# A two-layer graph network on one core: each node tile's last product of the second layer, in one piece or in two

## The chip, the cores and the metric

The kernel runs on one core of one Trainium2 chip. The metric is the time that the device takes for one execution, in microseconds (us); a kernel's time is the median of its runs.

## What is computed

There are 6250 nodes with 256 features and 200000 edges sorted by their target, `dst`; most edges end in low-numbered nodes. Both layers work on a normalised copy of the features.

```python
h = jnp.maximum(_layernorm(x, axis=-1), 0.0)
x = x + _L0_gnn_ref(h, edge_index, ...)   # (1+eps)*h + segment_sum(h[src], dst), then W1, relu, W2
h = jnp.maximum(_layernorm(x, axis=-1), 0.0)
hx = jnp.einsum('ni,rio->rno', h, weight)            # second layer: 8 relations
agg = jax.ops.segment_sum(hx[edge_type, src], dst, num_segments=num_nodes)
x = x + agg * 0.5 ** 0.5 + h_bias + (h @ loop_weight) * 0.5 ** 0.5
```

The kernel changes the order in the second layer: it sums the features h of a target's sources apart for each relation, and multiplies the eight sums of 128 nodes by the eight relation matrices afterwards.

## The kernel before

The kernel is written engine by engine: each engine has its own list of instructions in a fixed order, and semaphores join them. Nothing is planned at run time.

**The second layer in rounds.** Edges come in groups of 1024, eight tiles of 128. Edges of the lowest nodes are treated apart (below); the other 172 groups make rounds 0 to 171, and rounds 172 and 173 have no edges. Every round has eight slots, q = 0 to 7. For each round POOL issues eight indirect DMAs (`gather`, L845), each of which fetches 128 rows of h into a third of the buffer `rows` (three rounds fit, `SLOTS = 3`); round 169 has three. The first gather of round r waits until all the scatter products of round r - 3 are done (`s_bin`), since it overwrites their rows. ACT makes the round's one-hot matrices (L1003, L1007) a round ahead. PE multiplies rows by one-hots (`scatter_typed`, L1946), 16 products of 128x128 in a round, two in a slot. They land in PSUM in "bins" of one to eight tiles: with two tiles a bin, a bin takes two slots. DVE adds each bin to the running sums in SBUF (`add_bin`, L1620). Up to round 106 the bins take turns in two banks, from then on in four, so PE's bin n waits for DVE's addition of bin n - 2, or n - 4.

**The low nodes.** Up to round 104, PE also counts edges of the low nodes (`count`, L1796, four products of 128x392 for a tile), DVE adds the counts to a table after every second tile (`evacuate`, L1429, four additions) and makes the next keys (L1393), and PE multiplies the table by h (`densify`, L1833). Which slot holds how many of these comes from tables of costs (`hot_tables`), the same in both kernels.

**The final of a node tile.** 49 tiles of 128 nodes have one final each, in the rounds of the dictionary `finals`; one in eight early on, one in two from round 121 or so, and then 165, 167, 169, 170 and 172. Those that this text speaks of are in rounds 73, 76, 80, 84, 87, 91, 94, 97, 100 and 104. A final has these steps: PE turns the tile's h (`turn_h1`, two transposes, L1962) in slot 4, or in slot 0 from round `QUIET` = 108 on; ACT copies that to SBUF (`turned`, L1058) in slot 5, or 0; behind slot 7 PE does `final`: two products with `wloop` (L1974) and sixteen with `wrel`, eight relations by two halves (L1986), all into one bank; the last one tells DVE, which adds the rest and scales (`finish`, L1642) in slot 0 of the next round, before its further additions; SP stores the tile. ACT zeroes the sums that were used (L1065, `free_ring`) in slot 1 of the next round.

Each f32 product stands in the trace as two passes, so the sixteen of L1986 are x32 there, and a round's sixteen of L1946 are x32 too.

Of the kernel before, what the change touches and what calls it, by code (L numbers as in the profile page):

```python
# [100 lines left out]
def gnn_program(nc, x, src, dst, edge_type, W1, b1, W2, b2, eps, Wrel, rel_bias, Wloop, out):  # L101
    N, D = x.shape
    E, = src.shape
    R = Wrel.shape[0]
    P = 128
    C = D // P
    KT = 8
# [82 lines left out]
    NR1 = NG - LOW1 - MORE1  # L190
# [59 lines left out]
    for ready, j in sorted((tail_ready(j) if is_tail(j) else hot_ready(j), j) for j in range(NT)):  # L250
        r = ready
# [24 lines left out]
    def noded_by(s):  # L276

        if s < LATE:
            return 0 if s < 0 else min(HT // NN, counted(s - 1) // NN + 2)
        return min((HT + HT1) // NN, counted(s - 1) // NN + 2)  # L280
# [5 lines left out]
    def staged_by(s):  # L286

        return dense_done(s - 1) // DENSE
# [33 lines left out]
    first_bin = [sum(len(some) for some in bins_of[:r]) for r in range(NR1 + 1)]  # L322
# [24 lines left out]
    finals = {}  # L347
# [4 lines left out]
    QUIET = HOT1 + 3  # L352
    final_order = [finals[r] for r in sorted(finals)]
    final_no = {j: n for n, j in enumerate(final_order)}
# [41 lines left out]
    with ExitStack() as ctx:  # L396
# [3 lines left out]
        def sem(name):  # L400
            return ctx.enter_context(nc.semaphore(name))
# [238 lines left out]
        s_fin = sem("s_fin")  # L640
# [249 lines left out]
        def _(act):  # L890
# [48 lines left out]
            def stage_super(i, of):  # L939

                act.wait_ge(s_dense, i + 1)
                if i >= 1:
                    act.wait_ge(s_dturn, i)
                nc.scalar.copy(stage[:], of[:, 0:D]).then_inc(s_staged, 1)
# [123 lines left out]
            for r in range(ROUNDS1):  # L1068
                for q in range(KT):
                    s = LATE + KT * r + q  # L1070
                    for m in range(noded_by(s - 1), noded_by(s)):
                        make_nodes(m)
                    for i in range(staged_by(s - 1), staged_by(s)):
                        stage_super(i, bank[DENSED1])
                    for i in range(NSUP1 - 1):
                        if dense1_at[i] == KT * r + q:
                            for piece in range(4):
                                clear_count(i, piece)
                    if q == (0 if r >= QUIET else 5) and r in finals:
                        turned(final_no[finals[r]], bank[BACK if r >= QUIET else FRONT])  # L1080
                    if q == 0 and r + 1 < NR1:
                        typed_one_hots(r + 1)
                    if q == 1 and r == JOIN:
                        act.wait_ge(s_joined, 1)
                        free_ring(0)
                    if q == 1 and r - 1 in finals and finals[r - 1]:
                        act.wait_ge(s_fin, final_no[finals[r - 1]] + 1)
                        free_ring(finals[r - 1])
# [666 lines left out]
        def _(pe):  # L1755
# [207 lines left out]
                                               ident[:])  # L1963
                last.then_inc(s_turn, 1)

            def final(n, f, done):
                pos = f * P % RING
                pe.wait_ge(s_turned, n + 1)
                if n >= 1:
                    pe.wait_ge(s_out, n)  # L1970
                else:
                    pe.wait_ge(s_late, 48)
                for c in range(C):
                    nc.tensor.matmul(bank[FRONT][:, 0:D], h1t[:, c], wloop[:, c], start=c == 0, stop=False)  # L1974
                if f == 0:
                    pe.wait_ge(s_super, NSUP + NSUP1)
                    pe.wait_ge(s_joined, 1)
                    pe.wait_ge(s_binned, len(type_bins))
                else:
                    pe.wait_ge(s_binned, done)  # L1980
                    if pos == 0:
                        pe.wait_ge(s_edge, f * P // RING)
                for c in range(C):
                    for r in range(R):
                        of = typed_sums[:, c, r, pos:pos + P] if f else front_sums[:, c, r]
                        last = nc.tensor.matmul(bank[FRONT][:, 0:D], of, wrel[:, c, r],  # L1986
                                                start=False, stop=c == C - 1 and r == R - 1)
                last.then_inc(s_fin, 1)

            for r in range(ROUNDS1):  # L1990
                for q in range(KT):
                    s = LATE + KT * r + q
                    if q == (0 if r >= QUIET else 4) and r in finals:
                        turn_h1(final_no[finals[r]], finals[r], bank[BACK if r >= QUIET else FRONT], r >= QUIET)
                    if r < NR1:
                        scatter_typed(r, q)
                    for t in range(counted(s - 1), counted(s)):
                        count(t)
                    for i in range(turned_by(s - 1), turned_by(s)):
                        turn_super(i, bank[DENSED1])  # L2000
                    for d in range(dense_done(s - 1), dense_done(s)):
                        densify(d)
                if r in finals:
                    final(final_no[finals[r]], finals[r], first_bin[min(r, NR1)])

            pe.wait_ge(s_flag, 1)
            fits = pe.value_load(in_windows[0:1, 0:1], min_val=0, max_val=1)
            with pe.If(fits == 0):
# [50 lines left out]
                with pe.Fori(0, NT) as j:  # L2059
                    pe.wait_ge(q_out, j + 1)  # L2060
                    pe.wait_ge(q_agg, j + 1)
                    for c in range(C):
                        last = nc.tensor.transpose(bank[FRONT][:, c * P:(c + 1) * P], agg[:, c], ident[:])
# [24 lines left out]
```

## Time and profile before

| | |
|---|---|
| median of 3 runs | 2851.84 us (2850.49 to 2852.89) |
| profiled execution, its own time | 2849.26 us |
| its span, first to last instruction | 2847.5 us |
| mean granted TensorE clock | 0.92 of full speed |
| busy: PE, POOL, ACT, DVE | 86%, 74%, 51%, 46% |
| second layer | from about 1120 us to the end |

The durations come from the profiled execution, which took 2.58 us less than the median. Times at the start of a row count from the start of the span. Starts of matmuls are those of a pipeline, so a group's duration holds about 0.2 us that overlaps the next one. Rounds don't stand in the trace; they are found by counting finals and gathers.

### The profile page before, as it was taken

To read this page: it belongs to the slowest core of one execution; us is meant where nothing else is said; L and a number is where in the kernel's file an instruction comes from. 1 tells how busy PE (TensorE), PEld (TensorE's weight loads), DVE (VectorE), ACT (ScalarE), POOL (GpSimd) and SP (SyncE) were. 2 spreads that over 40 slices of the span, in tenths; PEclk is the share of its full clock that TensorE was granted. 3 is DMA by queue.
4 is the path that set the end of the run, shared out by engine and by line. 5 is a ranking of instruction groups with operands and counts; after the bars stand their busy time and mean duration, and the time that the engine had idled before them with its cause. 6 is when DMAs were issued, how large, how long until landed. Compare 5 with 4: busy or idle time off the path is not lost.

```text
span 2847.5 us, 47925 instructions
## 1 busy us (share of the span) xinstructions
PE 2440.1 (86%) x15058; PEld 2180.4 (77%) x15058; DVE 1315.2 (46%) x3451; ACT 1443.6 (51%) x3299; POOL 2093.9 (74%) x2168
## 2 busy tenths in 40 slices
PE   2888999999999985778798888898899788788889
PEld 1788889998888874567687777787788777777778
DVE  7866666766677632332322435233422233333332
ACT  7767555555444324545454555545544444444443
POOL 4777777777777777777777777777777777777775
PEclk8578999999999997889899999999999899999989
DMA  8444444444444436433333333333333444344443
GB/s 249 124 117 120 119 122 126 130 127 121 130 129 126 123 105 207 119 107 104 105 107 108 112 109 111 110 106 108 108 107 109 115 117 117 113 117 117 120 117 88
DMA packets 162833, 343.52 MB, mean 121 GB/s; under 512 B 39755, under 2 KB 92937, under 8 KB 162578
## 3 DMA queue, kind: packets, MB, share of 16 engines
q0 software_dynamic: 103296, 281.95, 34.8%
q1 hardware_dynamic: 58604, 56.08, 6.2%
q10 hardware_dynamic: 678, 2.40, 0.3%
q8 instruction: 122, 2.00, 0.3%
q14 instruction: 133, 1.09, 0.1%
HBM read 313.00 MB, written 27.27 MB: 119 GB/s over the span
## 4 chain that ended last, share of the span: by engine, by line
POOL 39%; PE 33%; issue 15%; DVE 6%; ACT 3%; DVEq 2%; DMA 2%; SPq 0%; ACTq 0%
POOL rows L845 39%; PE psum L1946 8%; PE psum L1986 6%; PE psum L1820 5%; PE psum L1833 4%; PE psum L1867 4%; PE psum L1804 1%; DMA rows<-h_rows,src_idx 1%; PE psum L1796 1%; DVE big L1620 1%; PE psum L1974 1%; DVE e_keys L1385 1%; DVEq L1599 1%; ACT big L1049 1%; PE psum L1896 1%
## 5 line engine op out<-in xcount | busy, mean ns | idle before, releaser
L845 POOL DMA_INDIRECT rows<-h_rows,src_idx x2150 | 2062.1, 959 | 694.8 <-issue 642.7
L1946 PE MATMUL psum<-onehot,rows 128*128 128x128 f32 x5484 | 844.1, 300 | 263.2 <-DMA rows<-h_rows,src_idx 203.7
L1946 PEld LDWEIGHTS psum<-onehot,rows 128*128 128x128 f32 x5484 | 793.5, 212 | 343.9 <-DMA rows<-h_rows,src_idx 228.2
L1003 ACT ACTIVATE onehot<-iota_p,typed 128x128 f32<-128x128 f32 x1376 | 420.4, 388 | 445.2 <-PE psum L1946 445.1
L1620 DVE TENSOR_TENSOR big<-big,psum 128x256 f32 x789 | 332.1, 421 | 623.2 <-PE psum L1946 493.4
L1867 PEld LDWEIGHTS psum<-onehot,rows 128*128 128x128 f32 x3116 | 491.6, 210 | 45.5 <-DMA rows<-h_rows,src_idx 15.5
L1867 PE MATMUL psum<-onehot,rows 128*128 128x80 f32 x3116 | 483.6, 284 | 13.0 <-DMA rows<-h_rows,src_idx 12.1
L1820 PE MATMUL psum<-big 128*128 128x256 f32 x1372 | 395.4, 388 | 6.1 <-DVE big L1412 6.1
L1986 PE MATMUL psum<-store,big 128*128 128x256 f32 x1568 | 346.4, 379 | 0.0
L958 ACT ACTIVATE e_node<-e_far,one 128x512 f16<-128x512 f16 x244 | 176.1, 722 | 331.5 <-PE psum L1804 196.6
L1986 PEld LDWEIGHTS psum<-store,big 128*128 128x128 f32 x1568 | 297.9, 190 | 40.5
L952 ACT ACTIVATE e_far<-iota_h,lows 128x128 f16<-128x128 f16 x976 | 310.3, 389 | 5.0 <-DVE keys L1197 1.5
L1412 DVE TENSOR_TENSOR big<-big,psum 128x490 f32 (+3 forms) x383 | 224.2, 585 | 174.7 <-PE psum L1804 114.2
L1804 PE MATMUL psum<-e_keys,e_node 128*128 128x490 f16 (+3 forms) x784 | 252.9, 356 | 46.9 <-DVE e_keys L1385 27.7
L1820 PEld LDWEIGHTS psum<-big 128*128 128x128 f32 x1372 | 253.8, 194 | 25.4 <-DVE big L1412 7.3
L1385 DVE TENSOR_SCALAR e_keys<-iota_h,keys 128x490 f16<-128x490 f16 (+3 forms) x784 | 240.6, 341 | 14.7 <-PE psum L1804 14.1
L1393 DVE TENSOR_SCALAR e_keys<-iota_h,typed 128x1568 f16<-128x1568 f16 x192 | 126.8, 661 | 170.3 <-PE psum L1796 169.4
L1007 ACT ACTIVATE onehot<-onehot,one 128x1024 f32<-128x1024 f32 x172 | 197.5, 1148 | 5.6
L1796 PE MATMUL psum<-e_keys,e_node 128*128 128x392 f16 x768 | 179.9, 361 | 0.0
L1833 PE MATMUL psum<-big 128*128 128x256 f32 x576 | 162.9, 387 | 11.8 <-DVE big L1429 11.8
L1642 DVE SCALAR_TENSOR_TENSOR w<-psum,w 128x256 f32<-128x256 f32 x49 | 20.8, 424 | 313.6 <-PE psum L1986 313.6
L1065 ACT COPY big<-zero 128x2048 f32<-128x2048 f32 x49 | 92.9, 1895 | 143.0 <-PE psum L1986 143.0
(185 smaller groups left out, 1589.4 us busy)
## 6 DMA issues: line engine op xcount, KB each, us to landing
rows<-h_rows,src_idx POOLq DMA_INDIRECT x2150, 2.8
h_rows<-h SPq DMA_DIRECT2D x49, 128.0 KB
rest_rows<-x SPq DMA_DIRECT2D x49, 128.0 KB
w<-rest_rows SPq DMA_DIRECT2D x49, 128.0 KB, 3.0
rows<-in_x_dram SPq DMA_DIRECT2D x12, 512.0 KB, 9.5
h_rows<-big SPq DMA_DIRECT2D x12, 512.0 KB, 5.1
x_in<-in_x_dram SPq DMA_DIRECT2D x48, 128.0 KB
out_dram<-w SPq DMA_DIRECT2D x48, 128.0 KB, 1.9
```

What stands on the lines that cost most here:

```text
L845: pool.indirect_dma_start(out=rows[:, b, k], out_offset=None, in_=table, in_offset=bass.IndirectOffsetOnAxis(ap=of[:, k:k + 1], axis=0),). ...
L952: last = nc.scalar.activation(e_far[:, k], iota_h[:, 0:P], ACT.Square, bias=lows[:, low + k:low + k + 1])
L1003: last = nc.scalar.activation(onehot[:, seq % 2, k], iota_p[:], ACT.Square, bias=typed[:, order1[r], k:k + 1], scale=-1.0)
L1385: nc.vector.tensor_scalar(e_key[:, t % NE, 0:n], iota_h[:, 0:n], keys[:, t:t + 1], None, ALU.is_equal).then_inc(s_made, 1)
L1412: nc.vector.tensor_tensor(cols, cols, bank[COUNT[n % 2]][:, 0:NA * w].rearrange("p (a w) -> p a w", w=w), ALU.add).then_inc(s_evac, 1)
L1620: nc.vector.tensor_tensor(cols, cols, bank[bin_bank[n]][:, 0:C * P].rearrange("p (r w) -> p r w", r=C * R), ALU.add).then_inc(s_binned, 1)
L1804: nc.tensor.matmul(bank[COUNT[n % 2]][:, 0:cols], e_node[:, t // NN % 2, t % NN], e_key[:, t % NE, 0:cols], start=t == a, stop=t == z - 1) ...
L1820: mm = nc.tensor.matmul(bank[DENSED[i % 2]][:, 0:D], cnt[:, i % 2, a], h[:, a], start=a == 0, stop=a == NA - 1)
L1833: mm = nc.tensor.matmul(bank[DENSED1][:, 0:D], cnt1[:, a].rearrange("p r w -> p (r w)"), h1_at[a], start=a == 0, stop=a == NA - 1)
L1867: mm = nc.tensor.matmul(of[:, c * W:(c + 1) * W], rows[:, b, k, c * P:(c + 1) * P], onehot[:, seq % 2, k, 0:W], start=k == 0, stop=k == ti ...
L1946: mm = nc.tensor.matmul(of[:, c * P:(c + 1) * P], rows[:, b, k, c * P:(c + 1) * P], onehot[:, seq % 2, k], start=first_one, stop=last_one)
L1986: last = nc.tensor.matmul(bank[FRONT][:, 0:D], of, wrel[:, c, r], start=False, stop=c == C - 1 and r == R - 1)
```

## The change

`final` is done in two calls in a round. Behind slot 5 it does its waits, the two loop products and the relations 0 to 3 (eight products); behind slot 7 it does the relations 4 to 7 (eight products), with no wait of its own. Both go into the same bank as before, and the second signals `s_fin`. So that the turned tile is there, `turn_h1` moves from slot 4 to slot 2 and ACT's copy from slot 5 to slot 3 in the rounds before 108; from 108 on they stay in slot 0. No instruction is added or dropped, and the orders of DVE, POOL and SP are the same.

```diff
--- before.py
+++ after.py
@@ -1076,7 +1076,7 @@
                         if dense1_at[i] == KT * r + q:
                             for piece in range(4):
                                 clear_count(i, piece)
-                    if q == (0 if r >= QUIET else 5) and r in finals:
+                    if q == (0 if r >= QUIET else 3) and r in finals:
                         turned(final_no[finals[r]], bank[BACK if r >= QUIET else FRONT])
                     if q == 0 and r + 1 < NR1:
                         typed_one_hots(r + 1)
@@ -1963,8 +1963,12 @@
                                                ident[:])
                 last.then_inc(s_turn, 1)
 
-            def final(n, f, done):
+            def final(n, f, done, part):
+
                 pos = f * P % RING
+                if part:
+                    relations(f, pos, range(R // 2, R))
+                    return
                 pe.wait_ge(s_turned, n + 1)
                 if n >= 1:
                     pe.wait_ge(s_out, n)
@@ -1980,17 +1984,21 @@
                     pe.wait_ge(s_binned, done)
                     if pos == 0:
                         pe.wait_ge(s_edge, f * P // RING)
+                relations(f, pos, range(R // 2))
+
+            def relations(f, pos, some):
                 for c in range(C):
-                    for r in range(R):
+                    for r in some:
                         of = typed_sums[:, c, r, pos:pos + P] if f else front_sums[:, c, r]
                         last = nc.tensor.matmul(bank[FRONT][:, 0:D], of, wrel[:, c, r],
                                                 start=False, stop=c == C - 1 and r == R - 1)
-                last.then_inc(s_fin, 1)
+                if R - 1 in some:
+                    last.then_inc(s_fin, 1)
 
             for r in range(ROUNDS1):
                 for q in range(KT):
                     s = LATE + KT * r + q
-                    if q == (0 if r >= QUIET else 4) and r in finals:
+                    if q == (0 if r >= QUIET else 2) and r in finals:
                         turn_h1(final_no[finals[r]], finals[r], bank[BACK if r >= QUIET else FRONT], r >= QUIET)
                     if r < NR1:
                         scatter_typed(r, q)
@@ -2000,8 +2008,8 @@
                         turn_super(i, bank[DENSED1])
                     for d in range(dense_done(s - 1), dense_done(s)):
                         densify(d)
-                if r in finals:
-                    final(final_no[finals[r]], finals[r], first_bin[min(r, NR1)])
+                    if q in (5, KT - 1) and r in finals:
+                        final(final_no[finals[r]], finals[r], first_bin[min(r, NR1)], q == KT - 1)
 
             pe.wait_ge(s_flag, 1)
             fits = pe.value_load(in_windows[0:1, 0:1], min_val=0, max_val=1)
```

PE at round 73, before. (`ident,big` is the turn, `store,bias_r` the loop products, `store,big` the relations, `onehot,rows` the scatter, `e_keys` the counts; `big` alone is the product of the low nodes' table.)

```order
L1946 MATMUL psum<-onehot,rows 128x128 x4
L1962 MATMUL psum<-ident,big 128x128 x2
L1946 MATMUL psum<-onehot,rows 128x128 x6
L1796 MATMUL psum<-e_keys,e_node 128x392 x4
L1946 MATMUL psum<-onehot,rows 128x128 x2
L1974 MATMUL psum<-store,bias_r 128x256 x2
L1986 MATMUL psum<-store,big 128x256 x16
```

The same place now:

```order
L1962 MATMUL psum<-ident,big 128x128 x2
L1946 MATMUL psum<-onehot,rows 128x128 x8
L1978 MATMUL psum<-store,bias_r 128x256 x2
L1993 MATMUL psum<-store,big 128x256 x8
L1946 MATMUL psum<-onehot,rows 128x128 x2
L1796 MATMUL psum<-e_keys,e_node 128x392 x4
L1946 MATMUL psum<-onehot,rows 128x128 x2
L1993 MATMUL psum<-store,big 128x256 x8
```

Four scatter products and one counted tile that stood ahead of the final now stand between its halves.

PE at round 76, before:

```order
L1962 MATMUL psum<-ident,big 128x128 x2
L1946 MATMUL psum<-onehot,rows 128x128 x4
L1796 MATMUL psum<-e_keys,e_node 128x392 x4
L1946 MATMUL psum<-onehot,rows 128x128 x4
L1833 MATMUL psum<-big 128x256 x3
L1974 MATMUL psum<-store,bias_r 128x256 x2
L1986 MATMUL psum<-store,big 128x256 x16
L1946 MATMUL psum<-onehot,rows 128x128 x2
```

And now:

```order
L1962 MATMUL psum<-ident,big 128x128 x2
L1946 MATMUL psum<-onehot,rows 128x128 x4
L1796 MATMUL psum<-e_keys,e_node 128x392 x4
L1946 MATMUL psum<-onehot,rows 128x128 x4
L1796 MATMUL psum<-e_keys,e_node 128x392 x4
L1978 MATMUL psum<-store,bias_r 128x256 x2
L1993 MATMUL psum<-store,big 128x256 x8
L1946 MATMUL psum<-onehot,rows 128x128 x4
L1833 MATMUL psum<-big 128x256 x3
L1993 MATMUL psum<-store,big 128x256 x8
L1946 MATMUL psum<-onehot,rows 128x128 x2
```

The three products with the low nodes' table, which are the first after an evacuation by DVE, stood before the whole final and now stand behind its first half.

PE at the end, from the scatter of round 167 to the final of round 169, before:

```order
L1946 MATMUL psum<-onehot,rows 128x128 x16
L1974 MATMUL psum<-store,bias_r 128x256 x2
L1986 MATMUL psum<-store,big 128x256 x16
L1946 MATMUL psum<-onehot,rows 128x128 x16
L1962 MATMUL psum<-ident,x 128x128 x2
L1946 MATMUL psum<-onehot,rows 128x128 x6
L1974 MATMUL psum<-store,bias_r 128x256 x2
L1986 MATMUL psum<-store,big 128x256 x16
L1962 MATMUL psum<-ident,h 128x128 x2
```

And now:

```order
L1946 MATMUL psum<-onehot,rows 128x128 x12
L1978 MATMUL psum<-store,bias_r 128x256 x2
L1993 MATMUL psum<-store,big 128x256 x8
L1946 MATMUL psum<-onehot,rows 128x128 x4
L1993 MATMUL psum<-store,big 128x256 x8
L1946 MATMUL psum<-onehot,rows 128x128 x16
L1962 MATMUL psum<-ident,x 128x128 x2
L1946 MATMUL psum<-onehot,rows 128x128 x4
L1978 MATMUL psum<-store,bias_r 128x256 x2
L1993 MATMUL psum<-store,big 128x256 x8
L1946 MATMUL psum<-onehot,rows 128x128 x2
L1993 MATMUL psum<-store,big 128x256 x8
```

Round 169, with three tiles, has four of its six scatter products ahead of the first half and two behind it.

## Rows read from the trace of the kernel before

**Rows 1.** The page: busy time by engine, the chain by engine, the gathers' group.

```profile
PE 2440.1 (86%) x15058; PEld 2180.4 (77%) x15058; DVE 1315.2 (46%) x3451; ACT 1443.6 (51%) x3299; POOL 2093.9 (74%) x2168
...
POOL 39%; PE 33%; issue 15%; DVE 6%; ACT 3%; DVEq 2%; DMA 2%; SPq 0%; ACTq 0%
...
L845 POOL DMA_INDIRECT rows<-h_rows,src_idx x2150 | 2062.1, 959 | 694.8 <-issue 642.7
```

**Rows 2.** Busy time of PE, PEld, DVE, ACT, POOL (us, instructions), then granted clock, DMA share, GB/s.

```profile
1800.00:2150.00 350.00, 314.36 (x1941) 280.27 (x1940) 121.46 (x263) 175.43 (x369) 251.82 (x265) 0.98 0.37 108
```

**Rows 3.** POOL's timeline: the first and the last of seven gathers that waited for PE.

```profile
1894.36 0.94 POOL L845 DMA_INDIRECT rows<-h_rows,src_idx  x1 [4.30 <-PE psum L1946]
...
2149.96 0.94 POOL L845 DMA_INDIRECT rows<-h_rows,src_idx  x1 [4.21 <-PE psum L1946]
```

**Rows 4.** PE's waits, 1800 to 2150 us: total us, times, longest.

```profile
PE psum L1946 <- DVE big L1620: 23.5, 15, 2.0
PE psum L1833 <- DVE big L1429: 6.5, 4, 2.1
PE psum L1844 <- ACT stage L944: 5.7, 3, 3.4
```

**Rows 5.** PE's waits, 2200 to 2790 us.

```profile
PE psum L1946 <- DMA rows<-h_rows,src_idx: 81.1, 31, 4.8
```

**Rows 6.** Timeline of round 73: start us, us, engine, line, what, idle before it.

```profile
1837.24 2.45 ACT L1003 ACTIVATE onehot<-iota_p,typed 128x128 f32<-128x128 f32 x8 [3.43 <-PE psum L1946]
...
1839.72 1.15 ACT L1007 ACTIVATE onehot<-onehot,one 128x1024 f32<-128x1024 f32 x1
...
1839.83 2.06 DVE L1429 TENSOR_TENSOR big<-big,psum 128x392 f32 x4 [0.42 <-PE psum L1796]
...
1840.78 0.35 ACT L1058 COPY bias_r<-psum 128x256 f32<-128x256 f32 x1
...
1842.44 0.96 DVE L1620 TENSOR_TENSOR big<-big,psum 128x256 f32 x2
...
1842.90 0.71 PE L1946 MATMUL psum<-onehot,rows 128*128 128x128 f32 x4 [1.47 <-DVE big L1620]
```

**Rows 7.** PE's timeline round the final of round 76.

```profile
1877.30 1.56 PE L1833 MATMUL psum<-big 128*128 128x256 f32 x6 [1.56 <-DVE big L1429]
...
1879.56 7.07 PE L1986 MATMUL psum<-store,big 128*128 128x256 f32 x32
...
1886.47 0.61 PE L1946 MATMUL psum<-onehot,rows 128*128 128x128 f32 x4
```

**Rows 8.** The timeline at the end of round 100, PE and POOL.

```profile
2134.30 1.03 PE L1974 MATMUL psum<-store,bias_r 128*128 128x256 f32 x4
...
2136.05 0.95 POOL L845 DMA_INDIRECT rows<-h_rows,src_idx  x1 [0.30 <-issue]
```

**Rows 9.** The timeline of the end, rounds 167 to 172.

```profile
2791.64 5.46 PE L1946 MATMUL psum<-onehot,rows 128*128 128x128 f32 x32 [1.92 <-DVE big L1620]
...
2796.94 1.03 PE L1974 MATMUL psum<-store,bias_r 128*128 128x256 f32 x4
...
2803.79 0.95 POOL L845 DMA_INDIRECT rows<-h_rows,src_idx  x1 [0.30 <-issue]
...
2811.70 0.42 DVE L1620 TENSOR_TENSOR big<-big,psum 128x256 f32 x1 [0.42 <-DVE big L1620]
...
2822.55 0.95 POOL L845 DMA_INDIRECT rows<-h_rows,src_idx  x1 [0.30 <-issue]
...
2831.22 3.73 PE L1946 MATMUL psum<-onehot,rows 128*128 128x128 f32 x32
...
2843.71 0.42 DVE L1642 SCALAR_TENSOR_TENSOR w<-psum,w 128x256 f32<-128x256 f32 x1 [8.02 <-PE psum L1986]
```

**Rows 10.** Busy time and granted clock in two short stretches.

```profile
1870.70:1873.90 3.20, 3.20 (x15) 2.56 (x14) 1.44 (x3) 0.37 (x1) 2.52 (x3) 0.50 0.42 123
...
2792.30:2795.50 3.20, 3.20 (x17) 3.20 (x16) 1.48 (x5) 1.32 (x2) 2.35 (x3) 0.50 0.32 90
```

## The prediction

> **What bounds the kernel now.** I read the page first, then the waits of each engine by stretch, then the timeline where a wait changes hands. The page gives two engines that take turns: POOL with the gathers holds 39% of the chain that ended last, PE 33%, and PE is busy for 86% of the span [rows 1]. A gather costs 0.95 us and 0.30 us of issue [rows 8], so a round of eight cannot take less than 10.0 us. The reader is to see where that pace breaks. In the second layer POOL waits for PE for over 0.5 us only seven times, first at 1894.36 us, last at 2149.96 us [rows 3]; the seven are 4.30, 0.94, 2.51, 2.83, 2.49, 2.63 and 4.21 us, 19.9 us in all, each ahead of the first gather of the round four behind a round with a final (80, 84, 88, 91, 98, 101, 104). Over 1800 to 2150 us POOL is busy for 251.8 of 350 us where 10 us a round would give 266, and PE for 314.4 [rows 2]. In that stretch PE waits for no rows: its waits are for DVE's additions (23.5 us), for DVE's evacuations (6.5 us) and for ACT's staging (5.7 us) [rows 4]. So from about 1800 to 2150 us the kernel runs at PE's pace. Before and behind it POOL leads: from 2200 to 2790 us PE waits 31 times for rows, 81.1 us [rows 5]. At the very end PE leads once more: it takes up round 167 at 2791.64 us when its rows land, and from there on has a backlog, as round 171's last gather starts at 2822.55 us while its scatter starts at 2831.22 us [rows 9].
>
> Hence a PE wait that goes counts fully between 1800 and 2150 us and behind 2791 us, and nothing elsewhere. A delay counts nothing where it stays under POOL's lead.
>
> **The work.** Nothing is added. A final takes 0.86 us for its loop products (1.03 less the overlap) and 6.91 us for its sixteen relations (1879.56 to 1886.47) [rows 7]. So the first part is 0.86 + 3.46 = 4.3 us and the second 3.5 us, the same sum as before. What the split can do is to lay 4.3 us of work that needs nothing from DVE two slots earlier, in front of products that wait for DVE.
>
> **Where it covers a wait.** In round 73 DVE starts the evacuation at 1839.83 us (2.06 us), makes a key, and reaches the additions at 1842.44 us; PE's slot 6 waits for them, 1.47 us [rows 6]. The first part now stands ahead of slot 6 and is three times as long as the wait, so **1.5 us** goes. In round 76 the first table product, in slot 7, waits 1.56 us for the evacuation [rows 7]; the count that ends that bin is in slot 5, ahead of the first part, so the 4.3 us cover the 2.0 us of evacuation: **1.6 us**. I went through the other finals of the stretch by the order of slots. In 80, 87, 97 and 100 no evacuation falls in the round. In 84 and 94 it comes in slot 1 and the waiting product in slots 2 to 4, too early; in 91 it comes in slot 4 and the wait would be in the next round's slot 0, which either arrangement covers. Evacuations of the next round's slots 0 and 1 stay behind `finish`, which waits for the second part, ended no sooner than now. Two waits out of some 20: 3.0 us.
>
> **Does it reach the end?** POOL's seven waits each end with the scatter of the round behind a final, which lies behind both parts and so comes 3.0 us earlier. The first shrinks from 4.30 to 1.3 us and is still a wait; behind it POOL and PE are both 3.0 us early, so the other six stay about as long as they are. Thus 3.0 us is handed to POOL at round 104 and carried by it to the rows of round 167.
>
> **The moved release.** The scatter of the final's own round now ends 4.3 us later, and the gather three rounds on waits for it. In round 100 the scatter ended by 2134.30 us and that gather, round 103's first, went at 2136.05 us [rows 8]: 1.75 us of room for 4.3, so POOL waits about 2.5 us anew there. All 3.0 us earlier: 2134.3 - 3.0 + 4.3 = 2135.6, and 10.0 us of gathers make 2145.6, while the first gather of round 104 waits for PE until 2149.96 - 3.0 = 2146.9 us anyway. So it costs nothing, with 1.3 us to spare. The same holds at 90, 97 and 100, with shorter waits. Outside the stretch the room is larger; the tightest is at round 170, where the scatter of 167 ends by 2796.94 and the gather goes at 2803.79 us [rows 9]: 6.8 against 4.3 us. If this cover were gone each would cost up to 2.5 us.
>
> **The earlier turn.** PE waits for ACT's copy at the first part. In round 73 that copy starts at 1840.78 us, right behind the one-hots, and is done at 1841.13 us; PE reaches the new place at 1842.90 - 1.47 = 1841.4 us or a little before [rows 6]. It fits by a hair there; in rounds with table products PE arrives some 2 us later. From 108 on nothing moves. Cost 0, with 0 to 0.2 us at 73.
>
> **The end.** Round 167's scatter takes 5.46 us [rows 9] against 3.7 for 32 passes at full clock; the stretch inside it is at a granted clock of 0.50 [rows 10], so most of the excess is the clock, which the split leaves. With the full clock DVE's pace of 0.85 us an addition would be the brake and the first part would free 0.7 us. Between 0 and 0.7 I take 0.4. In round 169 the relations need round 168's additions, the last of which starts at 2811.70 us [rows 9]; the first part would come there some 0.3 us before it ends, while it saves as much behind it: 0, within 0.2. Rounds 170 and 172 have no wait to cover. Sum of the end: 0.3 us.
>
> **The sum:** 1.5 + 1.6 + 0.3 = 3.3 us (rounded), 0.12%. The profiled execution took 2849.26 us and would take 2846.0; it lies 2.6 us under the median of 2851.84, so the median forecast is **2848.5 us**. A measurement of this kernel tells about 0.2%, 5.7 us, from no change: I expect a true but unprovable gain.
>
> **Rivals.**
> 1. *The clock.* Short stretches of low clock follow the longer waits: 1870.7 to 1873.9 us stands at 0.50, and PE is busy throughout it [rows 10]. There are four such in the bound stretch, 16 us together, which at half speed (1.2 for 2.4 GHz) cost up to 8 us. If new positions of the waits rid PE of two, another 3.2 us goes: 2845.3 us. For it: the waits that go are of the kind that precedes them. Against: the waits of 1.9 to 2.0 us, ahead of most of these stretches, are in other rounds and stay. 16%. The Trainium skill ("TensorE: Matmul & The Clock Gate", "HAM oscillation — how this bites in real kernels") puts the penalty at the throttled time times one minus 1.2/2.4, that is half of it; by it two stretches of 3.2 us would give the same 3.2 us.
> 2. *The gain is eaten.* POOL's new wait of 2.5 us at round 103 is harmless only while PE is later still at 104. If PE gets there earlier than I think, or gathers take more than 1.25 us, POOL's lead is gone and up to 2.5 of the 3.3 us are given back; or the two waits move on to the next evacuation, as PE arrives at it earlier, and all is given back. 2851.0 to 2851.8 us. For it: such a wait stands behind nearly every evacuation, 15 of them [rows 4]. Against: the evacuation after next starts only once PE's own counts are done, so it moves with PE. 16%.
> 3. *Slower: the copy is late.* In the final rounds 73 to 100, eight of them, ACT does 2.45 + 1.15 = 3.6 us of one-hots at the round's start, before the copy [rows 6]. If its order there makes each first part wait, 4.3 us of work stands behind ACT eight times. PE needs about 3 us to the end of slot 5 with scatter alone (24 passes at 3.73 / 32 us, and the turn) [rows 9], ACT 4.1 with the copy and more where it starts late; at 1.5 us a round that is 12 us: 2848.5 + 12 = 2860 us. It turns slower from 1.1 us each on. Against it: counts and table products fill these rounds, and round 73, the barest, shows the copy in time. 6%.
> 4. *Nothing else:* what I forecast, 62%.
>
> **Numbers.** Cases 2 and 4 lie within 0.2%; case 1 and a tail of 4 give faster. The range takes in case 1 at its lower end and case 2 with 1 us for the scatter of the runs: 2845.0 to 2853.0 us. Faster 0.18, same 0.75, slower 0.07.
>
> **What would show it.** In the new profile the waits of 1.47 and 1.56 us in rounds 73 and 76 are gone, no wait for ACT's copy stands at the first part, POOL's seven long waits become shorter, with new ones of 0 to 2.5 us at rounds 90, 97, 100 and 103, and the last gather starts 3 us earlier than 2822.55. I am wrong if PE waits for the copy, if round 104's first gather isn't about 3 us earlier, or if the number of low-clock stretches before it changes.

## The result

Over 22 runs of each kernel, the changed one took 2844.09 us in the median (2834.84 to 2852.4) and the one before 2847.64 us (2842.36 to 2852.89). The ratio is 0.9984 with a 95% interval of 0.9977 to 0.9992, so it saves 4.6 us (2.3 to 6.5); the two medians themselves lie 3.55 us apart. The interval leaves out no change at all, where the prediction had expected a gain too small to prove. The forecast was 3.3 us; the time itself lies 0.9 us below the stated range, whose middle was built on three runs of the kernel before with a median of 2851.84 us, 4.2 us above that of the 22.

The profiled execution of the changed kernel took 2837.87 us, span 2836.1 us. That is 11.4 us less than the span before, and its last gather starts 12.2 us earlier (2810.33 for 2822.55 us), but only part of either is the change. Up to the first gather of round 70 nothing in the gathers' order differs, yet it went at 1784.64 us instead of 1789.51; the gathers' own durations vary that much between executions. The part to compare is from that gather to the first one of round 104. I call it **the stretch**. It took 360.45 us before and 353.20 us now. Busy time of the engines in it, before first, then now (us, instructions; then granted clock, DMA share, GB/s):

```profile
1789.51:2149.96 360.45, 323.26 (x1997) 288.53 (x1998) 123.07 (x267) 179.31 (x379) 259.83 (x273) 0.98 0.37 108
```

```profile
1784.64:2137.84 353.20, 320.72 (x1997) 287.15 (x1997) 123.18 (x267) 178.45 (x379) 260.31 (x272) 0.98 0.39 110
```

The reader is to see two differences in PE's first column. With the same 1997 instructions PE is busy for 2.5 us less: in the traces its clock is low for 13.7 us of the stretch where it was 17.1. And it is idle for 353.20 - 320.72 = 32.5 us where it was 37.2. So 7.2 us = 4.7 us less idle + 2.5 us less busy. Not all of it belongs to the change, as **Is it chance?** below shows.

The waits of PE in the stretch now, against [rows 4] (total us, times, longest):

```profile
PE psum L1946 <- DVE big L1620: 19.5, 13, 2.0
PE psum L1844 <- ACT stage L944: 6.8, 3, 3.4
PE psum L1833 <- DVE big L1429: 4.7, 3, 2.1
```

One wait for an evacuation (L1429, round 76) and two for additions (L1620, 1.47 us in round 73 and 0.80 us in round 82) are gone. The waits for ACT's staging grew by 1.1 us, all of it in round 81, right ahead of the one of 0.80 us. Another wait for an addition shrank from 1.49 to 0.43 us in round 72, ahead of anything that the change moves in the stretch. Round 73 in the timeline of the changed kernel, against [rows 6]:

```profile
1833.77 2.07 DVE L1429 TENSOR_TENSOR big<-big,psum 128x392 f32 x4 [0.42 <-PE psum L1796]
1834.72 0.35 ACT L1058 COPY bias_r<-psum 128x256 f32<-128x256 f32 x1
1835.20 1.05 PE L1978 MATMUL psum<-store,bias_r 128*128 128x256 f32 x4
...
1836.09 3.62 PE L1993 MATMUL psum<-store,big 128*128 128x256 f32 x16
1836.32 0.96 DVE L1620 TENSOR_TENSOR big<-big,psum 128x256 f32 x2
1839.55 0.61 PE L1946 MATMUL psum<-onehot,rows 128*128 128x128 f32 x4
```

Most of the evacuation, the key and the two additions run beside the first part, and the scatter of slot 6 follows at 1839.55 us with no idle time. The copy is done at 1835.07 us, and the loop products start at 1835.20 without a wait. Round 76, against [rows 7]:

```profile
1861.66 1.16 PE L1946 MATMUL psum<-onehot,rows 128*128 128x128 f32 x8 [1.50 <-DVE big L1620]
...
1864.88 1.03 PE L1978 MATMUL psum<-store,bias_r 128*128 128x256 f32 x4
1865.74 3.62 PE L1993 MATMUL psum<-store,big 128*128 128x256 f32 x16
1869.19 1.05 PE L1946 MATMUL psum<-onehot,rows 128*128 128x128 f32 x8
1870.08 1.46 PE L1833 MATMUL psum<-big 128*128 128x256 f32 x6
1871.38 3.62 PE L1993 MATMUL psum<-store,big 128*128 128x256 f32 x16
```

The 1.56 us ahead of L1833 is gone. In the same round another wait, at its slot 2, is 1.50 us; before it was 1.94 us, and the stretch of low clock of [rows 10] came right behind it. Now the same place is at full clock, as the first row of the windows below shows (the second is a low stretch that both kernels have, in rounds 72 and 73):

```profile
1861.70:1865.00 3.30, 3.30 (x25) 2.87 (x26) 2.36 (x5) 1.47 (x3) 2.69 (x3) 1.00 0.38 98
1819.10:1825.70 6.60, 5.54 (x23) 4.68 (x24) 4.15 (x9) 4.08 (x11) 5.08 (x6) 0.51 0.38 105
```

POOL waits as forecast at new places. Its timeline at the first gathers of rounds 103 and 104, against [rows 3]:

```profile
2126.07 0.94 POOL L845 DMA_INDIRECT rows<-h_rows,src_idx  x1 [2.43 <-PE psum L1946]
...
2137.84 0.94 POOL L845 DMA_INDIRECT rows<-h_rows,src_idx  x1 [2.09 <-PE psum L1946]
```

The wait of 2.43 us at round 103 is new (2.5 forecast) and the one at 104 shrank from 4.21 to 2.09. The first of the old waits, 4.30 us at round 80, did not shrink to 1.3 us but is gone, as is that of 0.94 us at 84. There are eight waits over 0.5 us now, at 88, 90, 91, 98, 100, 101, 103 and 104, 12.5 us in all for 19.9.

### The profile page after: what moved, and what is told of

Read it like the earlier page. It is cut to its first block, busy times and chain, and to the rows that moved or that the text cites. A ratio compares the mean times of both kernels' runs of the same rounds, so it can differ in the third digit from the quotient of the medians.

```text
span 2836.1 us, 47925 instructions
## 1 busy us (share of the span) xinstructions
PE 2429.6 (86%) x15058; PEld 2177.4 (77%) x15058; DVE 1313.9 (46%) x3451; ACT 1438.9 (51%) x3299; POOL 2090.4 (74%) x2168
## 4 chain that ended last, share of the span: by engine, by line
POOL 39%; PE 33%; issue 15%; DVE 5%; ACT 4%; DMA 2%; DVEq 2%; SPq 0%; ACTq 0%
POOL rows L845 39%; PE psum L1946 8%; PE psum L1993 6%; PE psum L1820 5%; PE psum L1833 5%; PE psum L1867 4%; DMA rows<-h_rows,src_idx 2%; PE psum L1804 2%; PE psum L1796 1%; ACT big L1049 1%; PE psum L1978 1%; DVE e_keys L1385 1%; DVE big L1412 1%; PE psum L1896 1%; PE psum L1889 1%
## 5 line engine op out<-in xcount | busy, mean ns | idle before, releaser
L1620 DVE TENSOR_TENSOR big<-big,psum 128x256 f32 x789 | 332.3, 421 | 781.1 <-PE psum L1946 669.3
L1993 PE MATMUL psum<-store,big 128*128 128x256 f32 x1568 | 356.0, 380 | 0.1
L1833 PE MATMUL psum<-big 128*128 128x256 f32 x576 | 162.9, 387 | 8.7 <-DVE big L1429 8.7
L1429 DVE TENSOR_TENSOR big<-big,psum 128x392 f32 x244 | 122.2, 568 | 69.7 <-PE psum L1796 55.8
L1804 PEld LDWEIGHTS psum<-e_keys,e_node 128*128 128x128 f16 x784 | 107.3, 141 | 61.4 <-DVE e_keys L1385 25.3
```

What stands on the lines that cost most here:

```text
L1620: nc.vector.tensor_tensor(cols, cols, bank[bin_bank[n]][:, 0:C * P].rearrange("p (r w) -> p r w", r=C * R), ALU.add).then_inc(s_binned, 1)
L1804: nc.tensor.matmul(bank[COUNT[n % 2]][:, 0:cols], e_node[:, t // NN % 2, t % NN], e_key[:, t % NE, 0:cols], start=t == a, stop=t == z - 1) ...
L1833: mm = nc.tensor.matmul(bank[DENSED1][:, 0:D], cnt1[:, a].rearrange("p r w -> p (r w)"), h1_at[a], start=a == 0, stop=a == NA - 1)
```

## The experiments

All kernels are edits of the changed one. The table gives each ratio to the kernel before with its interval, and from each kernel's own profile the stretch, PE's busy time in it, and the difference, PE's idle time. The stretch is the sharper measure, since whole times scatter by over 10 us. The experiments ran in four groups on different chips, each with the kernel before beside them, whose median was 2846.6 to 2852.5 us, so the ratios are to be compared and not the medians.

| kernel | ratio (95%) | stretch us | PE busy | PE idle |
|---|---|---|---|---|
| before | 1 | 360.45 | 323.3 | 37.2 |
| before_again | | 360.53 | 323.1 | 37.4 |
| turn_only | 0.9991 (0.9979 to 1.0003) | 357.83 | 322.5 | 35.3 |
| but_73_76 | 0.9992 (0.9980 to 1.0004) | 356.88 | 319.9 | 37.0 |
| only_73_76 | 0.9976 (0.9964 to 0.9989) | 353.27 | 320.9 | 32.4 |
| the change | 0.9984 (0.9977 to 0.9992) | 353.20 | 320.7 | 32.5 |
| after_again | | 353.23 | 319.2 | 34.1 |
| copy_late | 0.9988 (0.9977 to 0.9999) | 353.87 | 320.9 | 32.9 |
| whole_at_5 | 1.0016 (1.0003 to 1.0029) | 363.72 | 325.5 | 38.2 |
| finish_2 | 0.9974 (0.9964 to 0.9985) | 352.86 | 320.6 | 32.2 |
| placed | 0.9962 (0.9947 to 0.9977) | 348.95 | 321.4 | 27.6 |
| useful_only | 0.9962 (0.9948 to 0.9976) | 346.07 | 318.5 | 27.6 |
| carried | 0.9948 (0.9933 to 0.9964) | 344.37 | 319.4 | 24.9 |
| carried_five | 0.9958 (0.9943 to 0.9973) | 346.92 | 318.6 | 28.4 |

**The change taken apart.** The first three kernels replace the test that calls `final`; `places` are the slots of its two parts: `(7, 7)` always in turn_only, as shown, `(5, 7) if r in (73, 76) else (7, 7)` in only_73_76, and `(7, 7) if r in (73, 76) else (5, 7)` in but_73_76.

```diff
-                    if q in (5, KT - 1) and r in finals:
-                        final(..., q == KT - 1)
+                    if r in finals:
+                        places = (7, 7)
+                        if q == places[0]: final(..., False)
+                        if q == places[1]: final(..., True)
```

turn_only, expected:

> The turn in slot 2 and the copy in slot 3 as in the change, but the final in one piece behind slot 7. Theory (two covered waits make the gain): the moves alone do nothing, 0 us within 1 us of the kernel before; the waits of about 1.5 us in rounds 73 (slot 6) and 76 (first table product) stand as before, and POOL's seven long waits sum to about 20 us. Rival (the earlier turn and copy free something): over 2 us faster, with the wait in round 73 or 76 shorter.

The stretch is 2.6 us shorter than before, but not by the rival's cause: the wait at the first table product of round 76 stands at 1.55 us and that of round 73 at 1.46 us, as the theory had it. Of the 2.6 us, 1.3 are there at the end of round 72 (see the table under **Is it chance?**). Then the wait at slot 2 of round 76 is down from 1.94 to 1.73 us, and no low clock follows it:

```profile
1872.20 1.16 PE L1946 MATMUL psum<-onehot,rows 128*128 128x128 f32 x8 [1.73 <-DVE big L1620]
...
1873.86 1.05 PE L1946 MATMUL psum<-onehot,rows 128*128 128x128 f32 x8
...
1878.02 1.56 PE L1833 MATMUL psum<-big 128*128 128x256 f32 x6 [1.55 <-DVE big L1429]
```

The eight passes of the second row take 1.05 us; with the low clock of the kernel before they took 1.90 us. Round 76 gives 1.8 us by this, and a longer low stretch later takes some back: in all, PE's clock is low for 17.1 us of the stretch, as before. In the whole time, -2.6 us with an interval from -6.0 to +0.9, nothing is shown.

only_73_76, expected:

> The final is split in rounds 73 and 76 alone, whole behind slot 7 in the 47 others. Theory: this is 3.0 of the change's gain, so 3 to 3.5 us under the kernel before and within 1 us of the changed kernel; both waits gone; no new POOL wait at rounds 90, 97, 100, 103. Rival (the gain comes from the many other splits or from the end): under 1 us of gain.

The theory holds, with more than the 3 to 3.5 us that it said: 353.27 us, the change's stretch to 0.1 us, from two split finals of 49. Against turn_only it is 4.6 us: 2.9 us of idle time, where I had forecast 3.0 for the two waits, and 1.7 us of busy time, with the clock low for 13.7 us in place of 17.1. The whole time is 6.8 us under the kernel before (3.1 to 10.2); these runs don't tell it from that of the change.

but_73_76, expected:

> The final is split everywhere except in rounds 73 and 76. Theory: 0 to 0.7 us faster than the kernel before, all of it at the end; POOL waits anew by up to 2.5 us at rounds 90, 97, 100 and 103 and less at the next first gather, with the first gather of 104 no earlier relative to that of 70. Rival (other splits carry the gain): 3 us or more faster. Rival (late release costs): over 1 us slower.

With the other 47 finals split and these two whole, PE's idle time is 37.0 us, that of the kernel before. The other splits cover no wait, and the late release costs none in sum. The stretch is nevertheless 3.6 us shorter, 3.4 us of it in busy time: 319.9 for 323.3 us with one instruction more. That is the clock again, low for 10.2 us in place of 17.1, and it missed my 0 to 0.7 us.

**Is it chance?** The two kernels once more, one profile each. Expected of before_again:

> The kernel before once more, for a second profile. From the first gather of round 70 to that of 104 it took 360.5 us in the first profile, with four stretches of low clock, one of them right behind the 1.94 us wait in round 76. Theory (that low stretch belongs to this kernel): 360 to 361 us again, with a low stretch at round 76. Rival (the place of the low stretches is chance): 357.5 to 359 us, no low stretch there, as in the kernel with the early turn alone.

The stretch is 360.53 us, and behind the wait of 1.94 us in round 76 stands the low clock again:

```profile
1868.60:1871.80 3.20, 3.20 (x15) 2.51 (x14) 1.30 (x3) 0.45 (x2) 2.59 (x3) 0.52 0.41 120
```

Expected of after_again:

> The changed kernel once more. From the first gather of round 70 to that of 104 it took 353.2 us. Theory: 353 to 354.5 us again, with POOL's new waits at rounds 90, 100 and 103. Rival (chance of the clock): 355 us or more.

353.23 us, from other parts: PE busy 1.6 us less than in the first profile, idle 1.6 us more, the clock low for 10.2 us in place of 13.7, and POOL's new wait at round 90 is missing. That the two sums agree to 0.1 us is luck, as the way there shows. The table has the time from the first gather of round 70 to the end of the scatter of some rounds, and to the first gather of 104, in us, and for the other profiles the difference from the kernel before:

| | 72 | 75 | 77 | 83 | 85 | 93 | gather 104 |
|---|---|---|---|---|---|---|---|
| before | 47.7 | 77.3 | 104.6 | 162.4 | 188.0 | 268.3 | 360.45 |
| before_again | 0.0 | 0.1 | 0.1 | 0.1 | 0.0 | 0.1 | 0.1 |
| turn_only | -1.3 | -1.3 | -3.1 | -3.2 | -3.3 | -2.4 | -2.6 |
| but_73_76 | 0.0 | 0.0 | -1.9 | -3.5 | -3.4 | -3.3 | -3.6 |
| only_73_76 | -1.3 | -3.0 | -6.9 | -7.0 | -5.3 | -6.9 | -7.2 |
| the change | -1.2 | -2.9 | -6.8 | -7.0 | -5.3 | -7.0 | -7.2 |
| after_again | 0.0 | -1.7 | -5.6 | -7.2 | -7.0 | -7.0 | -7.2 |

In both profiles of the change 1.7 us are gained in rounds 73 to 75 and 3.9 us in rounds 76 and 77: 5.6 us where the two waits and the low stretch of round 76 lie. The other 1.6 us come at places that differ. In the first profile 1.2 us are there at the end of round 72, where PE's order is the same in both kernels. PE waits 3.41 us for ACT there, and the clock was low already at the end of that wait; in the kernel before, and in after_again, it fell over a microsecond behind it. From the wait to the same later product it is 11.39 us before and 10.25 us in the change:

```profile
1824.66 0.44 PE L1844 MATMUL psum<-ident,stage 128*128 128x128 f32 x2 [3.41 <-ACT stage L944]
...
1836.05 1.16 PE L1946 MATMUL psum<-onehot,rows 128*128 128x128 f32 x8 [1.61 <-DVE big L1620]
```

```profile
1819.74 0.69 PE L1844 MATMUL psum<-ident,stage 128*128 128x128 f32 x2 [3.41 <-ACT stage L944]
...
1829.99 1.16 PE L1946 MATMUL psum<-onehot,rows 128*128 128x128 f32 x8 [1.72 <-DVE big L1620]
```

So part of the difference between two profiles is chance, 1 to 2 us at a place. The low stretch in round 76 stood in both profiles of the kernel before and in none of the twelve others, in which the wait ahead of it was 1.50 to 1.76 us. In whole_at_5 a low clock stands two rounds earlier, right behind a wait of 2.11 us in round 74, where it was 1.74 and 1.75 us at full clock in both profiles of the kernel before. But the length of the wait alone doesn't decide it. The same product of round 85 has the same wait in both profiles of the change; in the first its six passes run at the low clock, in the second at the full one:

```profile
1958.35 2.60 PE L1833 MATMUL psum<-big 128*128 128x256 f32 x6 [2.06 <-DVE big L1429]
```

```profile
1962.77 1.56 PE L1833 MATMUL psum<-big 128*128 128x256 f32 x6 [2.06 <-DVE big L1429]
```

That the shorter wait keeps the clock up in round 76 is therefore likely, by two profiles against twelve, and not shown.

**The late release.** whole_at_5 has `places = (5, 5)`: both parts behind slot 5. Expected:

> As the change, but both parts behind slot 5, nothing behind slot 7. The two waits stay covered, but the scatter of a final's round ends 7.8 us later than before, and only one round of 8.3 us then stands between it and the end of the next round's scatter, against 10.0 us of gathers. Theory (the late release is harmless only while PE's next round plus the second part last longer than a round of gathers): POOL waits at the third round behind a final in all of 80, 84, 87, 91, 94, 97 and 100, and about 1.7 us are lost at each that lies in the bound stretch, so 4 to 9 us slower than the change, 0 to 5 us slower than before. Rival (release has no cost): equal to the change within 1 us.

It is 4.6 us slower than before (0.9 to 8.3), 10.5 us longer in the stretch than the change against 4 to 9 forecast, though both waits stay covered. POOL now waits for PE at the third round behind a final (79, 83, 90, 94, 97, 100 and 103, but not 87), by 5.88 us at 103, and by 4.08 us at 84:

```profile
2143.20 0.94 POOL L845 DMA_INDIRECT rows<-h_rows,src_idx  x1 [5.88 <-PE psum L1946]
```

But PE's idle time names a second part that the theory didn't have. In round 81, PE waits for ACT's staging of a low-node sum, since ACT gets to it only after the next one-hots, which wait for the end of the scatter of round 80, and after the zeroings that stand behind them in its order. In its timeline:

```profile
1933.21 0.69 PE L1844 MATMUL psum<-ident,stage 128*128 128x128 f32 x2 [5.21 <-ACT stage L944]
```

The same wait is 0.63 us before, 1.75 us in the change and 0.63 us again in useful_only, where round 80's final is whole. So it follows the release: 0, 4.3 and 7.8 us later give 0.63, 1.75 and 5.21 us. Of the 10.5 us, 5.7 are idle time and 4.8 busy, the latter with 2008 instructions for 1997 and the clock low for 20.5 us in place of 13.7; how they split over the two causes wasn't tried.

**The copy.** copy_late has the turn in slot 4 and the copy in slot 5, as before, with the first part behind slot 5. Expected:

> As the change, but the turn in slot 4 and the copy in slot 5 as before, with the first part behind slot 5. Theory of the third rival of the prediction: the first part waits for the copy, in final rounds below 108, 0.3 to 1 us each where ACT is free (turn 0.4 us, copy 0.37 us, two semaphores, against one or two slots of PE work), some 4 us over the bound stretch, so the gain of the change is mostly gone: within 1.5 us of the kernel before. Rival (the early turn was needless): within 1 us of the change, no wait at the loop products over 0.2 us.

The rival held. The stretch is 0.7 us longer than the change's and idle time 0.5 us, and in the stretch no loop product waits over 0.2 us; ahead of it one waits 0.69 us for the copy, at 1658.0 us. In the stretch slots 4 and 5 give ACT enough time for its 0.37 us.

**Where more waits can be covered.** finish_2 moves DVE's `finish` alone:

```diff
-                    if q == 0 and r - 1 in finals:
+                    if q == 2 and r - 1 in finals:
                         finish(final_no[finals[r - 1]])
```

> The change with DVE's finish in slot 2 of the next round in place of slot 0, nothing else. In the changed kernel the evacuation in slot 0 of round 85 stands behind a finish that waits for the second part, and PE's first table product then waits 2.06 us. Theory: that wait goes (the second part, 3.5 us, covers the evacuation), 1.5 to 2 us over the bound stretch less than the change (353.2 us from the first gather of round 70 to that of 104, so 351.2 to 351.8). Rival (the later finish delays the next final or the output): no shorter, or longer at the end by over 1 us.

The wait of 2.06 us in round 85 is gone, as its PE timeline shows:

```profile
1953.21 3.62 PE L1993 MATMUL psum<-store,big 128*128 128x256 f32 x16
1956.66 1.05 PE L1946 MATMUL psum<-onehot,rows 128*128 128x128 f32 x8
1957.56 1.46 PE L1833 MATMUL psum<-big 128*128 128x256 f32 x6
```

Up to the first gather of round 91 the kernel is 1.7 us ahead of after_again (212.1 for 213.8 us from round 70), but at 98 only 0.4 us (286.6 for 287.0), and the stretch ends at 352.86. In between a stretch of low clock lies where after_again has none. It ends at 0.4 us under the change where 1.5 to 2 were forecast. That the wait goes is shown; that the clock took the gain back rests on one profile of each.

placed adds turn and copy in slot 0 and `places = {84: (3, 7), 94: (1, 7)}.get(r, (5, 7))`. Expected:

> Built on the change: turn and copy in slot 0 of every round, the first part behind slot 3 in round 84 and behind slot 1 in round 94 (behind slot 5 elsewhere), and DVE's finish in slot 2 of the next round in place of slot 0, so that an evacuation in slot 0 or 1 no longer waits for the second part. Theory: the waits of 1.5 us (round 84, slot 4), 1.1 us (round 94, slot 2) and 2.1 us (round 85, first table product) go too, 4.7 us more than the change, 8 us under the kernel before, as long as POOL's waits (12 to 20 us) leave room. Rival (POOL is the bound once PE is 3 us faster): no faster than the change, with POOL's waits gone at 88 and 98. Rival (the copy in slot 0 delays the one-hots by 0.6 us in each round with a final and that reaches PE): slower than the change.

348.95 us, 4.3 us under the change against 4.7 forecast, and 10.8 us under the kernel before (6.5 to 15.1) in the whole time. Idle time is 27.6 for 32.5 us, 4.9 us less, and busy time 0.6 us more.

useful_only is placed with `(7, 7)` in all rounds but 73, 76, 84 and 94:

> As placed (turn and copy in slot 0, finish in slot 2), but the final is split only in rounds 73 and 76 (behind slot 5), 84 (slot 3) and 94 (slot 1); whole behind slot 7 in the other 45 rounds. Theory (only splits that cover a wait pay): the bound stretch as short as in placed, 348.5 to 349.5 us, POOL's waits at rounds 100 and 103 gone (their sum instead at 101 and 104), whole time equal to placed within 1 us. Rival (the many splits help too): 1 us or more longer than placed in the stretch.

Idle time is the same 27.6 us, so the 45 other splits cover nothing. The stretch is 2.9 us shorter all the same, below the 348.5 to 349.5 forecast, and PE's busy time is 2.9 us less: the clock, low for 10.2 us in place of 17.1. The whole times can't be told apart.

carried is placed with the second part of two finals in the next round:

```diff
+    CARRIED = {73: 3, 91: 5}
...
+                    if q == CARRIED.get(r - 1):
+                        final(final_no[finals[r - 1]], finals[r - 1], 0, True)
...
-                        if q == places[1]:
+                        if q == places[1] and r not in CARRIED:
```

and `finish` and `free_ring` a slot behind it.

> As placed, and the second part of the finals of rounds 73 and 91 is carried into the next round, behind its slots 3 and 5, ahead of the products that wait 1.75 us (round 74, slot 4) and 1.9 us (round 92, slot 6) for an evacuation; their finish and the zeroing of the sums follow a slot later. Theory: both waits go, so the bound stretch is up to 3.6 us shorter than in placed (345.3 to 347 us), as far as POOL's lead leaves it: POOL's waits still sum to 8 us there. Rival (POOL is the bound by then): no shorter than placed, 348 to 349 us, with POOL's waits under 5 us. Rival (the late zeroing holds up DVE's additions): longer, with a wait for L1065 on DVE.

The stretch is 344.37 us, 4.6 us under placed and 16.1 us under the kernel before; the waits in rounds 74 and 92 are gone. At most 3.6 us were forecast for them; idle time fell by 2.7 us and busy time, with the clock low for 13.7 us in place of 17.1, by 1.9. PE's waits in it (its lines are numbered one higher):

```profile
PE psum L1947 <- DVE big L1621: 15.0, 10, 1.7
PE psum L1845 <- ACT stage L945: 6.8, 3, 3.4
PE psum L1947 <- DMA rows<-h_rows,src_idx: 1.6, 1, 1.6
PE psum L1834 <- DVE big L1430: 1.6, 1, 1.6
```

At 0.9948 it has the lowest ratio of this study, 14.8 us under the kernel before (10.2 to 19.1). carried_five splits only 73, 76, 84, 91 and 94:

> As carried, but the final is in two parts only in rounds 73, 76, 84, 91 and 94; whole behind slot 7 in the other 44. From the first gather of round 70 to that of 104, carried took 344.4 us with 13.7 us at low clock, useful_only 346.1 us. Theory (only covered waits and the clock make the difference; the ledger says 313.5 us, plus PE's waits, plus half of the time at low clock, within 1 us): 342.5 to 345 us, whole time equal to carried within its interval. Rival (the other splits helped in carried): 346 us or more.

Missed: 346.92 us. Its waits say why:

```profile
PE psum L1947 <- DVE big L1621: 16.2, 11, 1.9
PE psum L1845 <- ACT stage L945: 5.7, 3, 3.4
PE psum L1947 <- DMA rows<-h_rows,src_idx: 5.0, 3, 2.7
```

PE waited for rows three times, 5.0 us for 1.6. POOL had become the bound in places, and in this execution its gathers were slower: from round 80 to 84 they took 40.4 us for 40.0, with no wait among them. Whether the other splits help carried isn't settled; the whole times' intervals overlap.

## Why the prediction was right in its mechanism and wrong in its number

Two steps failed: the base, three runs whose median was taken to lie within 1 us of the true one, and the clock, which was held fixed.

- **What bounds the stretch.** Right. Every change of PE's time in it, from -16.1 to +3.3 us, reached the end: the last gather came 672.5 to 673.0 us behind the first gather of round 104 in nearly all profiles (674.5 and 674.8 in carried_five and whole_at_5).
- **The two waits, 3.0 us.** Right: both gone, 2.9 us of idle time between turn_only and only_73_76, which have the same start up to round 72. That the other finals of the stretch cover nothing is right too, by but_73_76's idle time.
- **The earlier turn, "cost 0".** It costs nothing, but the wait at slot 2 of round 76 fell from 1.94 to 1.73 us with it. It was 1.73 us with the split and the late turn too (copy_late), and 1.50 and 1.52 us in the two profiles of the change, which has both. The prediction had no term for this.
- **The clock.** The forecast kept it fixed and held two vanished low stretches, the first rival, at 16% with 3.2 us. Busy time fell by 2.5 us in the first profile and 3.9 in the second, with the same instructions. Where the kernel before had four low stretches, the change had three and then two, so the prediction's own sign of being wrong, another number of them, came true. The reason against the rival, that the waits of 1.9 to 2.0 us "are in other rounds and stay", is the step that failed: the one in round 76 did not stay, and round 76 gave 1.8 and 1.9 us in turn_only and but_73_76, where it is not split. The other low stretches come and go between executions of one kernel, which the forecast left out too. By the Trainium skill ("TensorE: Matmul & The Clock Gate", "HAM oscillation — how this bites in real kernels") the penalty is half of the throttled time. The traces agree: between turn_only and only_73_76 the time at low clock fell from 17.1 to 13.7 us, half of which is 1.7, and the busy time fell by 1.7 us.
- **The moved release.** Right in place and size at round 103 (2.43 for 2.5 us), and free there; the new wait at 90 stands in one profile of two, and at 97 there is none. It has a price that I didn't name, 1.1 us at ACT's staging in round 81, of which 0.80 us come back, as the wait behind it is gone. POOL's old waits didn't stay about as long: 19.9 us became 12.5, since PE was 7.2 us earlier and not 3.0.
- **The end, 0.3 us.** Not seen. From the last gather to the end of the span it took 24.9 us in both profiles of the kernel before, and 25.7 and 24.9 now. Round 169 gave nothing, as forecast; round 167 is at a low clock in the first profile of the change as well (5.49 us for 24 passes).
- **The sum.** 3.3 us forecast. In the stretch it was 7.2 us: idle time 4.7 or 3.3, the rest busy time. In the whole time, 4.6 us (2.3 to 6.5). The 5.6 us that lie in rounds 73 to 77 in both profiles are inside that interval; the 1.6 us that lie elsewhere may be chance. So the forecast came near the whole time's gain with a term missing: the two waits as said, and 1.8 us for round 76 that it had at nothing.
- **The time.** 2848.5 us was 4.4 us too high. 4.2 us of this is the base, whose median over 22 runs is 2847.64. The range allowed 1 us for the scatter of the runs. The three runs lay within 2.4 us of each other; the 22 lie within 10.5 us. This term put the time outside the range: 2851.84 less the 4.6 us would have been inside.
- **The second and third rival.** No new bound ate the gain, and no copy was late, not even in copy_late. What the second rival described, a release that is too late, appears in whole_at_5, with the second part moved forward as well.

## What to carry to other kernels

Splitting a block of work pays only where a piece lands directly ahead of a product that would wait; list the waits by slot, put pieces there, and leave the rest whole: two splits of 49, with the earlier turn, gave the change's whole gain, and covering five more waits by choice of place doubled it and more. Work ahead of the last use of a buffer delays whoever refills it and whoever prepares the next step, so check each queue behind that signal, not only the one in view. And state the scatter of the base from many runs before giving a range for a change of a tenth of a per cent.

## What was not expected of the hardware

The granted clock fell to half behind a wait of 1.94 us in round 76 both times, and at the same product it stayed full behind waits of 1.50 to 1.76 us in twelve profiles of other kernels. Where the low stretch was missing, round 76 took 1.8 to 1.9 us less, with the wait only 0.2 us shorter. Yet behind the same wait of 2.06 us at one product of round 85 the clock fell in one execution of the changed kernel and stayed full in another. The same work with the same wait ahead of it took 11.39 or 10.25 us, by where the low clock began. So two profiles of one kernel can reach the same time to 0.1 us by different parts (353.20 and 353.23 us, busy 320.7 and 319.2). Up to round 70, with the same gathers in the same order, the first gather of round 70 went between 1784.64 and 1793.37 us, a scatter that is larger than the change.
